# Self attention scores of two heads and their lines in four 32-row tiles, in float32

## The chip, the cores and the metric

The kernel runs on one core of one Trainium2 chip. The metric is device time in microseconds (us) of one execution, a median of several runs. The core's engines are TensorE (PE, matrix products), VectorE (DVE), ScalarE (ACT), GpSimd (POOL) and SyncE (SP, which here only issues DMAs). They run side by side and wait for each other through semaphores.

## The reference, cut to what matters

One decoder layer over 8 sequences of 256 tokens and width 256, all in float32.

```python
def attn(x, ...):                                 # 16 heads of 16
    q, k, v = split(x @ Wqkv.T + bqkv)
    write = exterior(x_prev @ W1w.T, x @ W2w.T)   # 6 numbers a head, unit length
    read  = exterior(x @ W1r.T, x @ W2r.T)
    Jw = write @ J6
    M = cumsum(Jw[..., :, None] * Jw[..., None, :], axis=tokens)
    bias = abs((read @ M) @ Jw.T) * bias_scale    # a 256 x 256 matrix a head
    p = softmax(causal(q @ k.T * 16 ** -0.5 + bias))
    return (p @ v) @ Wout.T + bout
def xattn(x, ctx, ...):                           # 16 heads of 64, context width 192
    q = x @ w_q;  k, v = split(ctx @ w_kv)
    return (softmax(q @ k.T * 64 ** -0.5) @ v) @ w_out + b_out
def ffn(x, ...):                                  # 32 experts, 4 a token, 256 slots each
    w, e = top_k(softmax(x @ gate_w.T), 4)        # weights made to sum to 1
    routed = sum(w * expert_e(x))                 # silu(x @ g) * (x @ u) @ down
    return routed + (silu(x @ sg) * (x @ su)) @ shared_down
x = layernorm(x + attn(x))
x = layernorm(x + xattn(x, ctx))
x = layernorm(x + ffn(x))
```

## The kernel before, in words

The program is written out pass by pass. A pass is a list of steps (`schedule`), and each engine walks the same list and does its part of every step, so this list is the order of the work on every engine. There is a lead pass, a first pass, six middle passes, an end pass and a last pass; then a loop over the 32 experts, and a final sum with the last norm. A middle pass holds three sequences at once: the cross attention of one, then the self attention of the next, and beside that, slot by slot, the projections and lines of the one after. The tables `beside_next`, `beside_self` and `own` say which step stands behind which slot.

In the cross attention a step `cross` works out the scores of two heads (L723, 64 rows of the array each, side by side) and a step `attend` turns the probabilities (L738) and multiplies them with the values (L767). Then `turn_heads` transposes the queries and keys of the self attention, and the 21 self slots follow: slot n works out the scores of head n, turns the probabilities of head n-3 (L635) and, in every other slot, multiplies two heads with their values (L650). ACT takes the absolute value of the line product (L989), DVE adds it to the scores and finds the row minimum of what is negated (L1319), ACT takes the exponentials (L961). Behind the slots come the values' projection, the output projection (L669), the norm, the transposes of x1 (L699) and the queries of the cross attention (L709).

Before the change the self scores are bfloat16 products of split numbers: q and k are each cut into parts (`pieces`; ACT makes the wide ones, L996 and L1000, DVE the rests), six parts of 16 stand in 96 rows, and one product over 96 rows (L618) gives the score. The lines are split likewise by POOL (`line_split`), six parts of 6 in 36 rows (L627). A product with the identity adds the causal mask (L620). `turn_heads` therefore transposes 64 + 32 bfloat16 tiles (L597, L600). The keys and values of the cross attention (L679, L688) take the context's 192 rows as 2 x 96. The shared expert of a sequence (L806, L814, DVE's `shared_up`) runs in the pass in which its routing is chosen.

Banks of PSUM go round in three rings: three for results that DVE takes (`d_free`, `d_ready`), three for ACT (`a_free`, `a_ready`), two for sums over several steps. A product waits until the bank's last content has been taken. Each engine works strictly through its own queue.

Of the kernel before, what the change touches and what calls it, by code (L numbers as in the profile page):

```python
# [45 lines left out]
CP = C // 2  # L46
# [7 lines left out]
PARTS = 6  # L54
# [12 lines left out]
def schedule(kind):  # L67
# [4 lines left out]
    if lead:  # L72
        return ([("gl", 0), ("proj", 0), ("proj", 1), ("take_gl", 0), ("lines", 0), ("lines", 1), ("lines", 2), ("norms", 0),
                 ("take_proj", 0), ("wide1", 0), ("wide1", 1), ("take_proj", 1), ("wide1", 2), ("wide1", 3), ("vproj", 0),
                 ("rest1", 0), ("rest1", 1), ("rest1", 2), ("rest1", 3)] + [("keys", c) for c in range(4)] +
                [("wide2", 0), ("take_v", 0), ("wide2", 1), ("rest2", 0), ("rest2", 1), ("wide2", 2), ("wide2", 3),
                 ("rest2", 2), ("rest2", 3), ("outer", 0), ("outer", 1), ("moment", 0), ("split", 1), ("take_moment", 0),
                 ("moment", 1), ("take_moment", 1), ("split", 0)])
# [3 lines left out]
    beside_next = {1: [("lines", 0)], 2: [("lines", 1)], 4: [("lines", 2)],  # L82
                   5: [("norms", 0)], 9: [("proj", 0), ("take_proj", 0)], 10: [("wide1", 0)],
# [3 lines left out]
                   19: [("moment", 1), ("take_moment", 1), ("split", 0), ("wide2", 2)], 20: [("wide2", 3)]}  # L87


    beside_self = {1: [("out2", 0)], 3: [("out2", 1)], 5: [("out2", 2)], 7: [("out2", 3)], 8: [("norm2", 0)],  # L90
                   10: [("norm2", 1)], 13: [("x2t", 0)], 14: [("shared", 0)], 15: [("gate", 0)], 16: [("choose", 0)],
                   18: [("choose", 1)]}


    own = {16: [("keys", 0), ("keys", 1)], 17: [("sums", 0)], 18: [("keys", 2)], 19: [("turn_out", 0)]}
    if cross_part:
        steps.append(("vals", 2))
        for n in range(CROSS_SLOTS):
            steps.append(("cross", n))
            if n == 0:  # L100
                steps.append(("vals", 3))
            steps.append(("attend", n))
    if not self_part:
        return steps + [("out2", q) for q in range(4)] + [("norm2", 0), ("norm2", 1), ("x2t", 0), ("gate", 0), ("choose", 0), ("choose", 1),
                        ("place", 0), ("shared", 0), ("place", 1), ("silu", 0), ("shared", 1), ("place", 2)]
# [3 lines left out]
    for n in range(SELF_SLOTS):  # L109
        steps.append(("self", n))  # L110
        if next_part:
            steps += beside_next.get(n, [])
# [3 lines left out]
    tail = [("vproj", 0), ("outputs", 0), ("take_v", 0), ("out", 0), ("vals", 0), ("norm1", 0), ("vals", 1), ("place", 0),  # L116
            ("queries", 0), ("keys", 3), ("queries", 1), ("rest2", 0), ("rest2", 1), ("rest2", 2), ("rest2", 3), ("place", 1), ("silu", 0), ("shared", 1), ("place", 2)]
    steps += [k for k in tail if (cross_part if k[0] in ("keys", "place", "silu", "shared") else
                                  next_part if k[0] in ("vproj", "take_v", "rest2") else True)]
# [1572 lines left out]
```

## Time and profile before

| | us |
|---|---|
| median of 3 runs | 1083.82 |
| lowest, highest | 1082.84, 1086.91 |
| the profiled execution | 1083.51 |
| its span, first to last instruction | 1081.7 |
| PE busy in the span | 939.0 |
| DVE, ACT, POOL busy | 703.1, 526.5, 352.8 |

The profile is taken from one execution. "Busy" is the time in which an engine has an instruction at work; matmuls overlap in PE's pipeline, so their busy times add up to more than they cost in a row. The chain of waits follows the work that ended last back from the end: each piece is the time that a group of instructions adds to that chain. Float32 matmuls appear as two instructions each; float32 transposes as one. "PEclk" is the clock that was granted to PE, as a share of 2.4 GHz.

### The profile page before, as it was taken

Reading aid. Unit: us, or ns where it says so; the run is one execution under the profiler, and the core shown is the slowest. Engines: PE = TensorE matmul, PEld = TensorE weight load, DVE = VectorE, ACT = ScalarE, POOL = GpSimd, SP = SyncE. Lnnn points to the kernel's source line nnn. Section 1 sums busy time; section 2 is a strip of 40 time slices with the busy share of each in tenths; the row PEclk is TensorE's granted clock in tenths of the full one; section 3 lists DMA queues with packets and bytes.
Section 4 is the critical chain, followed back from the end, with each engine's and each line's share of the span. In section 5 each row is a group of like instructions: output and inputs, shape, how many; then the busy total and the mean of one; then the engine's idle time right before and its main releaser. Section 6 shows DMA issues by size and latency. Waiting matters only on the chain.

```text
span 1081.7 us, 18010 instructions
## 1 busy us (share of the span) xinstructions
PE 939.0 (87%) x6227; PEld 671.6 (62%) x6227; DVE 703.1 (65%) x2133; ACT 526.5 (49%) x1589; POOL 352.8 (33%) x361
## 2 busy tenths in 40 slices
PE   3798999999999999999999999999999973999700
PEld 2555676767675767676667666676667652888600
DVE  6467577767777767877687768776865553333267
ACT  1365567356735672667357736763673421223200
POOL 1432004250534143323423151425001405377701
PEclk9779999999999999999999999999999995999955
DMA  9940000010011001000100020001000015689373
GB/s 291 412 189 20 8 2 1 21 47 2 1 35 33 2 2 44 23 2 1 59 9 1 1 66 2 2 1 56 2 1 10 31 53 163 206 286 298 116 280 117
DMA packets 48678, 78.31 MB, mean 72 GB/s; under 512 B 7488, under 2 KB 37504, under 8 KB 48400
## 3 DMA queue, kind: packets, MB, share of 16 engines
q1 hardware_dynamic: 38096, 51.98, 14.7%
q0 software_dynamic: 8192, 16.82, 4.4%
q10 hardware_dynamic: 2304, 8.39, 2.2%
q8 instruction: 51, 0.84, 0.4%
q14 instruction: 35, 0.29, 0.1%
HBM read 41.48 MB, written 35.72 MB: 71 GB/s over the span
## 4 chain that ended last, share of the span: by engine, by line
PE 69%; DVE 12%; POOL 6%; issue 5%; ACT 5%; DMA 3%; ACTq 0%; POOLq 0%; DVEq 0%; SPq 0%
PE bank L723 6%; PE bank L679 5%; PE bank L778 5%; PE bank L767 5%; PE bank L709 5%; PE bank L635 5%; PE bank L738 4%; PE bank L650 4%; POOL by_token L1150 3%; PE bank L627 3%; PE bank L597 2%; PE bank L566 2%; PE bank L618 2%; ACT prpt L970 2%; DVE nm L1374 2%
## 5 line engine op out<-in xcount | busy, mean ns | idle before, releaser
L1095 POOL TENSOR_TENSOR rn<-ss,powers 128x64 f32<-128x64 f32 x8 | 84.6, 10574 | 259.6 <-DVE ss L1281 259.6
L970 ACT ACTIVATE prpt<-bank,nm 128x256 f32<-128x256 f32 x256 | 117.7, 472 | 80.1 <-DVE nm L1374 80.1
L1374 DVE TENSOR_REDUCE nm<-bank 128x2 f32<-128x512 f32 x128 | 82.2, 683 | 58.4 <-PE bank L723 58.4
L961 ACT ACTIVATE prpt<-abnl,nm 128x128 f32<-128x128 f32 (+1 forms) x256 | 113.7, 447 | 4.9 <-DVE nm L1319 4.2
L1319 DVE CUSTOM_DVE_ANT_0 abnl<-abnl,bank,nsgn 128x128 f32<-128x128 f32 (+1 forms) x256 | 95.0, 411 | 0.9 <-issue 0.3
L989 ACT ACTIVATE abnl<-bank 128x384 f32<-128x384 f32 x128 | 62.1, 485 | 59.1 <-PE bank L627 58.8
L723 PE MATMUL bank<-kt,abnl 64*128 64x256 f32 x512 | 72.6, 401 | 13.0 <-ACT prpt L970 12.9
L1537 DVE COPY prpt<-bank 128x512 f32<-128x512 f32 x128 | 81.7, 679 | 0.0
L635 PE MATMUL bank<-cst,prpt 128*128 128x128 f32 x384 | 70.3, 294 | 3.5 <-DVE nm L1319 2.8
L723 PEld LDWEIGHTS bank<-kt,abnl 64*128 64x128 f32 x512 | 45.2, 186 | 45.2 <-ACT prpt L970 36.3
L738 PE MATMUL bank<-cst,prpt 128*128 128x128 f32 x512 | 71.7, 280 | 0.9
L1118 POOL DMA_INDIRECT slots<-x,slot_i x64 | 62.6, 978 | 22.7 <-issue 22.7
L738 PEld LDWEIGHTS bank<-cst,prpt 128*128 128x128 f32 x512 | 54.7, 141 | 24.4 <-ACT prpt L970 20.8
L679 PE MATMUL bank<-ct,wkv_s 96*128 96x256 f32 x256 | 63.4, 399 | 5.1 <-DVE wq_s L1526 5.1
L1123 POOL DMA_INDIRECT owners<-ids,slot_i x64 | 61.3, 957 | 19.5 <-issue 19.5
L767 PE MATMUL bank<-prpt,v 128*64 128x256 f32 x512 | 67.6, 390 | 0.0
L1150 POOL DMA_INDIRECT by_token<-kt,hp x64 | 62.4, 974 | 14.9 <-issue 14.8
L906 PE MATMUL bank<-o,prpt 128*128 128x256 f32 x256 | 62.7, 389 | 1.2 <-DVE o L1575 1.2
L778 PE MATMUL bank<-wo_s,o 128*128 128x256 f32 x256 | 60.9, 383 | 0.9 <-DVE o L1168 0.9
L688 PE MATMUL bank<-wkv_s,ct 96*128 96x512 f32 x128 | 59.7, 599 | 0.0
L679 PEld LDWEIGHTS bank<-ct,wkv_s 96*128 96x128 f32 x256 | 48.9, 198 | 14.7 <-issue 8.2
L709 PE MATMUL bank<-x1t,wq_s 128*128 128x256 f32 x256 | 56.7, 379 | 0.8 <-DVE x1t L1368 0.8
(213 smaller groups left out, 1990.2 us busy)
## 6 DMA issues: line engine op xcount, KB each, us to landing
slots<-zero SPq DMA_DIRECT2D x16, 512.0 KB, 5.8
by_token<-zero SPq DMA_DIRECT2D x16, 512.0 KB, 5.8
prpt<-wgu SPq DMA_DIRECT2D x32, 256.0 KB, 3.3
qks<-wdn SPq DMA_DIRECT2D x32, 128.0 KB, 3.6
abnl<-slots SPq DMA_DIRECT2D x16, 256.0 KB, 3.9
wall_s<-slots SPq DMA_DIRECT2D x16, 256.0 KB, 4.2
prpt<-by_token ACTq DMA_DIRECT2D x8, 512.0 KB, 5.3
xp<-xT SPq DMA_DIRECT2D x8, 256.0 KB, 3.1
```

What stands on the lines that cost most here:

```text
L635: mm = pe.transpose(o[:, c * P:(c + 1) * P], pr[:, h % RING, c * P:(c + 1) * P], ident)
L679: mm = pe.matmul(o[:, c * T:(c + 1) * T], wkv_s[:, k, (2 * n + c) * P:(2 * n + c + 1) * P], ct[:, k, :], start=(k == 0), stop=(k == 1))
L709: mm = pe.matmul(o[:, c * T:(c + 1) * T], wq_s[:, k, (2 * n + c) * P:(2 * n + c + 1) * P], x1t[:, k, :], start=(k == 0), stop=(k == 1))
L723: mm = pe.matmul(o[m][:, j * T:(j + 1) * T], qt[r, p, j * P:(j + 1) * P], kt2[r, p, :], start=True, stop=True)
L738: mm = pe.transpose(o[:, i * T + j * P:i * T + (j + 1) * P], pr[:, h % RING, j * T + i * P:j * T + (i + 1) * P], ident)
L767: mm = pe.matmul(o[m * XD:(m + 1) * XD, p % 2 * T:(p % 2 + 1) * T], v2[:, i, h * XD:(h + 1) * XD], pt[:, h % RING, i * T:(i + 1) * T], sta ...
L778: mm = pe.matmul(o[:, j * D:(j + 1) * D], o2t[:, k, j * P:(j + 1) * P], wo_s[:, k, :], start=(k == 0), stop=(k == 7))
L961: ins = nc.scalar.activation(pr[:, h % RING, cols], nl[:, h % RING, cols], ACT.Exp, bias=nm[:, h % RING, j:j + 1], scale=-1.0, accum_out=r ...
L970: ins = nc.scalar.activation(pr[:, h % RING, j * T:(j + 1) * T], o[:, j * T:(j + 1) * T], ACT.Exp, bias=nm2[:, h % RING, j:j + 1], scale=1 ...
L1150: pool.indirect_dma_start(out=by_token[:, :], out_offset=bass.IndirectOffsetOnAxis(ap=own_now[:, 2 * s + c:2 * s + c + 1], axis=0), in_=ye ...
L1319: ins = nc.vector.tensor_tensor_reduce(out=nl[:, h % RING, cols], in0=ab[:, h % RING, cols], in1=o[:, cols], scale=nsgn[:, HEAD[h]:HEAD[h] ...
L1374: nc.vector.tensor_reduce(nm2[:, h % RING, :], bank[u.a_bank("s", h)][:, :].rearrange("p (j t) -> p j t", j=TT), X, ALU.max, negate=True). ...
```

## The change

The scores of a pair of heads and their two line products are now float32 products in four tiles of 32 rows each: head 2p in rows 0 to 15, head 2p+1 in rows 32 to 47, their lines in rows 64 to 69 and 96 to 101. The buffer `stage` holds q and lines (and k and lines) of a pair side by side in 128 columns, zero elsewhere, so that one float32 transpose turns a pair. The bfloat16 splits on ACT, DVE and POOL go. A self slot holds two heads, and there are 10 slots. The keys and values of the cross attention take the 192 rows as 3 x 64 and split the columns over two 64-row tiles; half of the values are taken by DVE instead of ACT. The shared expert of all sequences moves into the last pass and uses ACT's Silu; its input is `base_all`, which now also takes the place of `x2`. The first experts' weights stand in `stage`.

```diff
-S_STEPS, X_STEPS, N_STEPS, SPLIT_STEPS = 4, 23, 7, 8
+S_STEPS, X_STEPS, N_STEPS = 4, 21, 7
-CROSS_SLOTS, SELF_SLOTS = PAIRS + 2, H + 5
+CROSS_SLOTS, SELF_SLOTS = PAIRS + 2, PAIRS + 2
...
+    own = {8: [("keys", 0), ("sums", 0)], 9: [("turn_out", 0), ("keys", 1)]}
     if cross_part:
-        steps.append(("vals", 2))
         for n in range(CROSS_SLOTS):
             steps.append(("cross", n))
             if n == 0:
-                steps.append(("vals", 3))
+                steps += [("vals", 1), ("take_vals", 0)]
             steps.append(("attend", n))
     if not self_part:
...
+        steps += [("xs", 0), ("xs", 1)] + [("out2", q) for q in range(4)]
+        steps += [("norm2", 0), ("up", 0), ("norm2", 1), ("x2t", 0), ("gate", 0), ("choose", 0), ("up", 1), ("xs", 2),
+                  ("choose", 1), ("place", 0), ("place", 1), ("hidden", 0), ("hidden", 1)]
+        for b in range(2, B):
+            steps += [("up", b), ("down", b - 2)] + [("xs", b + 1)] * (b + 1 < B - 1) + [("hidden", b)]
+        return steps + [("down", B - 2), ("down", B - 1), ("place", 2)]
...
+    tail = [("vproj", 0), ("outputs", 0), ("choose", 1), ("take_v", 0), ("out", 0), ("vals", 0), ("norm1", 0), ("place", 0),
+            ("queries", 0), ("moment", 1), ("take_moment", 1), ("queries", 1), ("place", 1), ("place", 2)]
```

On PE, the head transposes, the scores of a pair, and the keys and values of the cross attention:

```diff
+                def turn_heads(m):
...
+                    for w in range(2):
+                        o = (d_free if w else a_free)("t", w, m)
+                        for g in range(2):
+                            for j in range(TT):
+                                mm = pe.transpose(o[:, g * T + j * P:g * T + (j + 1) * P], stage[:, w, j, 2 * m + g, :], ident)
+                        mm.then_inc(d_ready if w else a_ready, 1)
...
+                def scores(p):
+                    act_took("t", 0, p // 2)
+                    vec_took("t", 1, p // 2)
+                    ox = d_free("x", 2 * p), d_free("x", 2 * p + 1)
+                    oy = a_free("y", 2 * p), a_free("y", 2 * p + 1)
                     for j in range(TT):
                         cols = slice(0, P) if j == 0 else slice(P, 3 * P)
+                        for f in range(2):
+                            r = slice(32 * f, 32 * f + DH)
+                            pe.matmul(ox[f][:, cols], st_q[r, p, j * P:(j + 1) * P], keys_turned[r, p, 0:(j + 1) * P],
+                                      start=(j == 0), stop=False)
+                        for f in range(2):
+                            r = slice(64 + 32 * f, 64 + 32 * f + 6)
+                            mm = pe.matmul(oy[f][:, cols], st_q[r, p, j * P:(j + 1) * P], keys_turned[r, p, 0:(j + 1) * P],
+                                           start=True, stop=True)
...
                 def keys(n):
...
+                        cols = slice((2 * n + c) * P, (2 * n + c + 1) * P)
+                        for k in range(CC):
+                            for f in range(2):
+                                r = slice(f * XD, (f + 1) * XD)
+                                mm = pe.matmul(o[f][:, c * T:(c + 1) * T], wkv_s[r, k, cols], ct[r, k, :],
+                                               start=(k == 0), stop=(k == CC - 1))
...
                 def vals(n):
+                    free, ready_sem = (d_free, d_ready) if n else (a_free, a_ready)
...
+                            mm = pe.matmul(o[f][:, :], ct[r, k, n * P:(n + 1) * P], wkv_s[r, k, 512:1024],
+                                           start=(k == 0), stop=(k == CC - 1))
...
                     elif name == "self":
-                        if n < H:
+                        if n < PAIRS:
                             scores(n)
-                        if 0 <= n - 3 < H:
-                            turn(n - 3)
-                        if 0 <= n - 6 < H and n % 2 == 0:
-                            values(n - 6)
+                        if 1 <= n <= PAIRS:
+                            turn(2 * n - 2)
+                            turn(2 * n - 1)
+                        if n >= 2:
+                            values(2 * n - 4)
```

On ACT, a self slot:

```diff
                     elif name == "self":
+                        if n < PAIRS:
+                            for h in (2 * n, 2 * n + 1):
+                                nc.scalar.activation(ab[:, h % RING, :], ready("y", h)[:, 0:384], ACT.Abs
+                                                     ).then_inc(a_done, 1)
+                        if 1 <= n <= PAIRS:
+                            h = 2 * n - 2
+                            nc.scalar.copy(pt[:, h % RING, 0:384], ready("pt", h)[:, 0:384]).then_inc(a_done, 1)
+                        if n < PAIRS:
+                            exps(2 * n)
+                            exps(2 * n + 1)
```

On POOL, the lines into the staging buffer:

```diff
-                    elif name == "split":
...
+                    elif name == "stage":
+                        pool.wait_ge(outer_done, 2 * u.n + 1)
+                        for c in range(2):
+                            pool.tensor_copy(by_pairs(stage[:, 1, :, :, :].rearrange("p j g n -> p (j g) n"), 64, 6, c),
+                                             by_heads(lraw[:, :, :], c)).then_inc(lines_ready, 1)
```

On DVE, the second half of the shared expert:

```diff
+                def shared_down(b):
+                    dve.wait_ge(scattered, 16 * TT * K * (b + 1))
+                    base = base_all[:, b, :, :].rearrange(flat)
+                    tt(base, ready("down", b)[:, :], base, ALU.add).then_inc(d_done, 1)
```

The order of PE's instructions before, in two self slots of a middle pass (scores of one head, mask, lines, then the transposes of an earlier head and, in the first, the values of two heads):

```order
L618 MATMUL bank0<-kt2,v2 128x128
L620 MATMUL bank0<-mask_s,ident_b 128x128
L618 MATMUL bank0<-kt2,v2 128x256
L620 MATMUL bank0<-mask_s,ident_b 128x128
L627 MATMUL bank4<-lkt,lqt 128x128
L627 MATMUL bank4<-lkt,lqt 128x256
L635 MATMUL bank1<-cst,prpt 128x128 x3
L650 MATMUL bank7<-prpt,v 32x256 x2
L650 MATMUL bank7<-prpt,v 32x128 x2
```

And the same place after, one slot of two heads (kt2 and v2 hold the turned keys and queries; L585 are scores, L589 lines, L595 the mask, L603 the transposes, L618 the values):

```order
L585 MATMUL bank0<-kt2,v2 128x128
L585 MATMUL bank1<-kt2,v2 128x128
L589 MATMUL bank4<-kt2,v2 128x128
L589 MATMUL bank5<-kt2,v2 128x128
L585 MATMUL bank0<-kt2,v2 128x256
L585 MATMUL bank1<-kt2,v2 128x256
L589 MATMUL bank4<-kt2,v2 128x256
L589 MATMUL bank5<-kt2,v2 128x256
L595 MATMUL bank0<-mask_s,ident_b 128x128 x2
L595 MATMUL bank1<-mask_s,ident_b 128x128 x2
L603 MATMUL bank3<-cst,prpt 128x128 x3
L603 MATMUL bank2<-cst,prpt 128x128 x3
```

Four products to four banks now follow one another, the masks come behind all of them, and the transposes of two heads stand in one run.

PE between the transposes of x1 and the second cross scores, before (L699 the transposes, L679 keys, L709 queries, L814 the shared expert's second half, L688 values, L723 cross scores):

```order
L699 MATMUL bank<-cst,x 128x128 x4
L679 MATMUL bank<-ct,wkv_s 128x256 x4
L709 MATMUL bank<-x1t,wq_s 128x256 x16
L814 MATMUL bank<-shdn_s,sgh 128x256 x2
L688 MATMUL bank<-wkv_s,ct 128x512 x2
L723 MATMUL bank<-kt,abnl 128x256 x4
L688 MATMUL bank<-wkv_s,ct 128x512 x2
L723 MATMUL bank<-kt,abnl 128x256 x4
```

and after (L675, L557 and L558 the moments of the lines, L685 queries, L699 cross scores, L663 values):

```order
L675 MATMUL bank<-cst,x 128x128 x4
L557 MATMUL bank<-oo,ones 128x288
L558 MATMUL bank<-oo,cst 128x288
L557 MATMUL bank<-oo,ones 128x288
L558 MATMUL bank<-oo,cst 128x288
L685 MATMUL bank<-x1t,wq_s 128x256 x16
L699 MATMUL bank<-kt,abnl 128x256 x4
L663 MATMUL bank<-wkv_s,ct 128x512 x6
L699 MATMUL bank<-kt,abnl 128x256 x4
```

Between the queries and the first cross scores nothing is left, and the moments stand where keys stood.

PE in the last pass, from the routing products to the experts, before (L797 routing, L823 to L826 the places of the tokens, L806 and L814 the shared expert, L897 the first expert):

```order
L797 MATMUL bank<-gate_s,x2t 128x32 x4
L823 MATMUL bank<-before,ones_b 128x32
L826 MATMUL bank<-chosen,before_b 128x32
L823 MATMUL bank<-before,ones_b 128x32
L825 MATMUL bank<-chosen,ones_b 128x32
L826 MATMUL bank<-chosen,before_b 128x32
L806 MATMUL bank<-x2t,shgu_s 128x256 x4
L814 MATMUL bank<-shdn_s,sgh 128x256 x2
L897 MATMUL bank<-cst,abnl 128x128 x8
```

and after, up to the second of eight sequences (L773 routing, L791 and L799 the shared expert, L781 its transposes, L808 to L811 the places):

```order
L773 MATMUL bank<-gate_s,x2t 128x32 x4
L791 MATMUL bank<-mr,shgu_s 128x256 x4
L781 MATMUL bank<-cst,base_all 128x128 x4
L808 MATMUL bank<-before,ones_b 128x32
L811 MATMUL bank<-chosen,before_b 128x32
L808 MATMUL bank<-before,ones_b 128x32
L810 MATMUL bank<-chosen,ones_b 128x32
L811 MATMUL bank<-chosen,before_b 128x32
L791 MATMUL bank<-x1t,shgu_s 128x256 x4
L799 MATMUL bank<-shdn_s,oo 128x256 x2
L781 MATMUL bank<-cst,base_all 128x128 x4
```

A first half and four transposes of the shared expert moved ahead of the places, and the rest of eight sequences' work stands between the places and the first expert.

## Rows read from the trace of the kernel before

**Rows 1.** The page's head: span and instructions.
```profile
span 1081.7 us, 18010 instructions
```

**Rows 2.** Busy time by stage; the columns are named in the first line.
```profile
core 0: us, PE busy (x) PEld busy (x) DVE busy (x) ACT busy (x) POOL busy (x), PEclk, DMA share, GB/s
57.99:100.52 42.53, 38.21 (x243) 21.37 (x242) 30.68 (x128) 30.09 (x97) 15.29 (x8) 0.84 0.21 84
431.34:536.32 104.98, 101.82 (x714) 71.57 (x714) 77.59 (x239) 61.62 (x190) 34.72 (x32) 1.00 0.06 18
470.57:518.88 48.31, 47.84 (x319) 32.46 (x318) 37.10 (x152) 33.33 (x107) 15.86 (x9) 1.00 0.00 1
844.63:916.50 71.87, 47.45 (x280) 31.93 (x280) 36.82 (x89) 20.90 (x77) 21.36 (x25) 0.82 0.24 69
```

**Rows 3.** Chain of waits, a middle pass: start, us, engine, result, line, count.
```profile
442.01 1.06 PE bank L723 x8
443.08 1.02 PE bank L738 x8
...
462.63 3.70 PE bank L597 x64
...
466.59 1.95 PE bank L600 x32
...
500.66 1.92 PE bank L806 x8
...
505.56 3.65 PE bank L679 x16
...
518.88 1.98 PE bank L669 x8
...
524.51 0.66 PE bank L699 x4
...
526.90 6.91 PE bank L709 x32
533.81 0.86 PE bank L814 x4
534.67 1.72 PE bank L688 x4
```

**Rows 4.** Timeline of PE, the first two self slots: start, us, engine, line, operation.
```profile
470.57 0.22 PE L618 MATMUL bank<-kt,v 96*128 96x128 bf16 x1
...
471.88 1.35 PE L778 MATMUL bank<-wo_s,o 128*128 128x256 f32 x5
```

**Rows 5.** Chain of waits in a self slot and behind it.
```profile
475.56 1.73 PE bank L778 x8
...
497.02 0.89 ACT prpt L961 x4
497.91 0.39 ACT abnl L989
...
499.37 0.52 PE bank L635 x3
499.88 0.77 PE bank L650 x8
```

**Rows 6.** Groups by line: ACT's copies of the queries; busy us, mean ns.
```profile
L1012 ACT COPY abnl<-bank 128x512 f32<-128x512 f32 x32 | 18.7, 585 | 38.5 <-PE bank L709 38.5
```

**Rows 7.** Timeline of PE at the end of the lead pass.
```profile
48.58 3.74 PE L597 MATMUL bank<-ident_b,qks 128*96 128x128 bf16 x64
```

**Rows 8.** Timeline of the last pass: slot numbers on DVE, the first expert on PE.
```profile
897.77 0.17 DVE L1469 CAST slot_i<-fd 128x8 uint32<-128x8 f32 x1
...
916.53 2.03 PE L897 MATMUL bank<-cst,abnl 128*128 128x128 f32 x8 [12.25 <-DMA abnl<-slots]
```

More of the change, by code:

```diff
@@ L115, in schedule @@
         steps += [k for k in own.get(n, []) if cross_part or k[0] != "keys"]
[L116 to L119, printed above, removed]
-    return steps
-def turned(w):
-    return [("t", w, n) for n in range(2 * TT if w < 2 else TT)]
+        if next_part:
+            steps += beside_next.get(n, [])
+    tail = [("vproj", 0), ("outputs", 0), ("choose", 1), ("take_v", 0), ("out", 0), ("vals", 0), ("norm1", 0), ("place", 0),
+            ("queries", 0), ("moment", 1), ("take_moment", 1), ("queries", 1), ("place", 1), ("place", 2)]
+    steps += [k for k in tail if (cross_part if k[0] in ("choose", "place") else
+                                  next_part if k[0] in ("vproj", "take_v", "moment", "take_moment") else True)]
+    return steps
 def plan(steps):
@@ L176, in plan @@
             d.append(("lg",))
-        elif name == "shared" and n == 0:
-            a += [("sg", 0), ("sg", 1)]
-        elif name == "shared":
-            d.append(("sh",))
+        elif name == "up":
+            a.append(("up", n))
+        elif name in ("xs", "down"):
+            d.append((name, n))
         elif name == "place" and n == 0:
@@ L331, in build @@
         slot_i = sb("slot_i", [P, TT * K], U32)
-        sge, sgg, sgu, sgr = (o2[:, 0, n * T:(n + 1) * T] for n in range(4))
-        sgh = sb("sgh", [P, T])
+        xst = [x1t] + [mr[:, :, :, :].rearrange("p a n c -> p (a n c)")[:, 0:2 * T].rearrange("p (k t) -> p k t", k=2)]
+        sil, hid = (oo[:, j, 0:2 * T].rearrange("p (s t) -> p s t", s=2) for j in range(TT))
         base_all = sb("base_all", [P, B, TT, D])
@@ L620, in scores @@
-                        mm = pe.matmul(o[:, 2 * j * P:(2 * j + 1) * P], ident_b[:, :], mask_s[:, h, :],
-                                       start=False, stop=True)
-                    mm.then_inc(d_ready, 1)
-                    o = a_free("y", n)
-                    rows = slice(64 * (h % 2), 64 * (h % 2) + PARTS * 6)
-                    for j in range(TT):
-                        cols = slice(0, P) if j == 0 else slice(P, 3 * P)
-                        mm = pe.matmul(o[:, cols], lqt[rows, h // 2, j * P:(j + 1) * P],
-                                       lkt[rows, h // 2, 0:(j + 1) * P], start=True, stop=True)
@@ L631, in turn @@
+                    for f in range(2):
+                        for j in range(TT):
+                            mm = pe.matmul(ox[f][:, 2 * j * P:(2 * j + 1) * P], ident_b[:, :], mask_s[:, HEAD[2 * p + f], :],
+                                           start=False, stop=(j == TT - 1))
+                        mm.then_inc(d_ready, 1)
                 def turn(h):
@@ L1023, in part_a @@
                                            ).then_inc(share_ready, 1)
-                    elif name == "shared" and n == 0:
-                        o = ready("sg", 0)
-                        nc.scalar.activation(sge[:, :], o[:, 0:T], ACT.Exp, scale=-1.0)
-                        nc.scalar.copy(sgg[:, :], o[:, 0:T]).then_inc(a_done, 1)
-                        nc.scalar.copy(sgu[:, :], ready("sg", 1)[:, 0:T]).then_inc(a_done, 1)
                     elif name == "choose" and n:
@@ L1308, in moment @@
                         mr[:, 2 * j:2 * j + 2, :, :].rearrange("p a n c -> p (a n) c"), X, ALU.add))
-                    ins = tt(lraw[:, 0, hs, :], rm[:, hs, :], absb[:, :].unsqueeze(2).to_broadcast([P, H, 6]), ALU.mult)
+                    for c in range(2):
+                        ins = tt(by_pairs(stage[:, 0, j, :, :], 64, 6, c), by_heads(rm[:, hs, :], c),
+                                 by_heads(absb[:, :].unsqueeze(2).to_broadcast([P, H, 6]), c), ALU.mult)
                     if j == TT - 1:
```

371 lines of the change are left out of this document (152 added, 219 removed), and 3 rows, old and new, of the table beside_next.

## The prediction

> **What bounds the kernel now.** The profiled execution took 1083.5 us, 1.8 more than its span [rows 1], and lies 0.3 below the median of the three runs, 1083.8; the sum is made against it. First I read busy time by stage [rows 2]. Six passes of the middle repeat one pattern: the one from 431.34 lasts 104.98, TensorE (PE) is busy for 101.82 of it and holds the full clock (granted 1.00). In its self attention stage PE is busy for 47.84 of 48.31 while DVE and ACT stand at 37.10 and 33.33. Then I read the chain of waits of that pass [rows 3]: from one start of the cross scores to the next it is nearly all PE, piece after piece, with DVE and POOL on it only where layer norm is worked out. So a middle pass costs what PE's instructions cost in a row, and I price instructions by their step in that chain and not by their busy time, which counts the pipeline's tail. The two ends differ: the first self stage has PE busy for 38.21 of 42.53 at clock 0.84, the last pass 47.45 of 71.87.
>
> **Prices.** A float32 matmul is two instructions. The queries, 32 of them with 256 columns, take 6.91 [rows 3]: 0.216 each, a "beat". The cross scores, L723, put two 64-row tiles side by side: eight such instructions take 1.06, which is four beats (0.86) and 0.20 for entering and leaving the tiling. So two row tiles run fully abreast. Eight float32 transposes of 128 columns take 1.02: 0.108 each and 0.16 to start. 512 columns take 1.72 / 4 = 0.43.
>
> **The change in a middle pass, on PE.**
> Head transposes: 3.70 + 1.95 = 5.65 for 96 in bfloat16 [rows 3]; now 32 in float32, 32 x 0.108 + 0.16 = 3.6. Saved 2.0.
> Scores: two heads take 1.31, from 470.57 to 471.88 [rows 4]. Now two heads and their two line products are 16 instructions in four tiles; if all four run abreast that is two beats of 128 and two of 256 columns, 0.65, plus 0.20, plus four mask products at 3.70 / 64 = 0.058, plus 0.1 to get back to the whole array: 1.18. Saved 0.13 for each of eight pairs, 1.0. The trace holds no four row tiles, so I bound this: two at a time cost 1.30 for the group, one after another 2.59. I take four abreast, since the nearest row, L723, shows no loss from one tile to two.
> That choice meets a rule of the Trainium skill, "TensorE: Matmul & The Clock Gate", section "Measured speedup vs the span model": four row tiles gained 3.07, not 4. By that the group is 2.59 / 3.07 = 0.84, an estimate, and 64 groups add 12; no run here shows four row tiles yet.
> Keys of the cross attention: 32 instructions in 96-row tiles, 16 of which take 3.65 [rows 3], so 7.3; now twice 24 instructions in two 64-row tiles, each 12 beats + 0.20 = 2.79. Saved 1.7.
> Values of the cross attention: four calls of 1.72, three on the chain and the fourth inside a wait for ACT; now two calls of 6 x 0.43 + 0.20 = 2.78, one on the chain and one in that wait. Saved 5.16 - 2.78 = 2.4.
> Shared expert: 1.92 + 0.86 = 2.8 leaves the pass [rows 3].
> Sum 9.9. ACT and DVE lose the bfloat16 splits, POOL the line splits; in this stage they were beside PE, so I count nothing. Their cover matters for the waits that come in.
>
> **New waits in that pass.** (a) Behind the queries the shared expert's second half and a value call used to run while ACT took the last query copy, 0.585 [rows 6]. Now the cross scores follow at once: 0.7 late. (b) From the end of the output projection (518.88 + 1.98) to the transposes of x1 at 524.51 the norm takes 3.65 [rows 3]; two value calls filled 3.44 of it, now one fills 2.78 and the routing products a little: 0.5 late. The expert choice that now stands on DVE ahead of this norm has PE's second key call (2.79) and the value projection to hide in; behind it on DVE are the copies that feed the norm. If that cover fails, 1 to 2 are added. (c) A slot now holds two heads. Its loop through ACT and DVE is abs 0.39, logits and hand-over 1.07 (from 498.30 to 499.37), two heads of exponentials 2 x 0.89 [rows 5]: 3.24. PE's slot is 1.18 for scores, 6 x 0.108 + 0.16 = 0.81 for transposes, 0.77 for values and 1.73 for a quarter of the output projection (or a projection of like size) where one stands beside: 4.5 in six slots, and 2.8 with some small products in the two others. So PE stays the slower one in six slots and waits a little in two: 0.5. (d) DVE takes two value copies before the third row maximum: 0.3. Together 2.0.
> A middle pass thus gains 7.9, and the pass after the six, which lacks only projections, the same: 7 x 7.9 = 55.
>
> **The ends.** Lead: head transposes start at 48.58 [rows 7] and the first scores at 57.99, 9.4 later, waiting for POOL's splits; now 3.6 and the line projections, which take 2.0 in a middle pass (466.59 + 1.95 to 470.57 [rows 3, 4]): 3.8 saved. First self stage: at 42.53 it is bound by turns of PE, ACT and DVE; eight slots of about 3.5, the loop of (c) with some of DVE's line work behind it, and 6 for the two last slots and the value projection give 34 to 36: 7 saved, with 0 and 10 as bounds. Last pass: seven more shared experts. From the slot numbers (897.77) to the first expert (916.53) PE waited 18.8 for the scatter [rows 8]; the new work there is six first halves of 1.92, eight second halves of 0.86 and transposes, about 20, and starts some 2.5 before the slot numbers. But one transposed copy now stands on DVE ahead of the expert choice, behind a first half (1.92) and four transposes on PE; some of that falls into time in which PE waited, and I let the scatter start 1.5 later: +2 in all, 0 if it all hides, +17 if that work ran at half clock.
> Sum: -55 - 7 - 3.8 + 2 = -64. **1083.5 - 64 = 1020.**
>
> **Rivals.**
> 1. Fewer than four tiles abreast. For: the tiles have few rows and many instructions, 32 with weight loads in 0.65. Against: L723's two tiles cost exactly half. Two at a time adds 0.65 x 8 pairs x 8 passes = 42: 1062. The Trainium skill's 3.07 above would make it 1032.
> 2. The two-head slot runs at the pace of the loop ACT, DVE, ACT with its hand-overs instead of PE's. For: abs of the next pair stands behind both heads' exponentials on ACT, so the loop is serial; DVE has line work and norms in the same slots. Against: 3.24 against 4.5. At 5.0 a slot the self stage is 8 x 5.0 + 9 for its last two slots, 49 against 48.31: all gain there goes, and a pass keeps only head transposes and values less the tail's waits, about 3.2: 7 x 3.2 + 3.8 - 2 = 24, 1060.
> 3. Slower: in the self stage the clock falls to its lower level, 1.2 GHz. For: the first self stage stood at a mean of 0.84 with PE idle for a tenth [rows 2], and the new slots make PE wait in bigger pieces. Against: in the middle passes PE is idle for 0.5 of 48 at 1.00, and my slots leave little more. Some 30 of the stage's 38 of PE work are columns; at half clock they double. Half the stage so slowed costs 15 a pass, 120 in eight: 1140. It decides from 8 a pass on, a little over a quarter of the stage.
>
> **How the numbers follow.** My forecast has 0.62; 1000 to 1040 is its own range. Better than it, under 990, 0.08: with waits (a) to (d) absent and the first self stage 10 shorter the sum is 7 x 9.9 + 10 + 3.8 = 83, 1000, and if the 0.20 of each pair's tiling hid as well, 64 x 0.2 = 13 more, 987. Rival 1 has 0.10, rival 2 0.12, rival 3 0.08. The range 990 to 1062 leaves out the 0.08 below, rival 3 and the tails of rivals 1 and 2, in all under 0.2. A difference under 0.5% (5.4) cannot be told from none. Faster: 0.62 + 0.08 + 0.10 + 0.12 less 0.03 for sizes of rivals 1 and 2 that end near zero, 0.89. Same 0.03, slower 0.08.
>
> **What would show it.** Right: middle passes of about 97; four tiles' matmuls starting within tens of ns, their group at about 0.85 a pair; head transposes at 3.6; clock 1.00 in the self stage; PE's waits there under 2 a pass; the first expert within 5 of the slot numbers plus 18.8. Wrong: a group of 1.3 or more; ACT or DVE releasing PE in most slots; a granted 0.5 in a middle pass; experts held by PE's shared work. A middle pass over 102 us would say that the sum by chain steps is not the time.

## The result and the profile after

The changed kernel takes 1058.01 us (median of 6 runs, 1053.32 to 1059.57) against 1083.33 for the kernel before in the same measurement: ratio 0.9768, 95% interval 0.9747 to 0.9789. It is faster by 25, where 64 were forecast; the time lies inside the range of 990 to 1062, near its upper end. The profiled execution is the fastest of the six, 1053.3, so its trace shows 30 of gain and not 25; what the others spent more isn't in it.

The head of its page, to be set beside [rows 1]:

```profile
span 1051.4 us, 18507 instructions
```

I cut both spans at the same places: the first head transposes, the first self scores, each first cross score, and POOL's first scatter by token, from which the end takes 146.2 before and 145.8 after. The table is worked out from first starts in the timelines; the last column anticipates the version with two mended places (label both, below).

| stretch, us | before | forecast | after | difference | mended |
|---|---|---|---|---|---|
| start to head transposes | 48.58 | 0 | 42.47 | -6.1 | 42.57 |
| to the first self scores | 9.41 | -3.8 | 5.75 | -3.7 | 5.75 |
| first pass, to cross scores | 58.43 | -7 | 55.24 | -3.2 | 53.96 |
| six middle passes | 629.9 | -47 | 612.3 | -17.6 | 588.7 |
| end pass | 98.29 | -7.9 | 90.93 | -7.4 | 90.94 |
| last pass, to the scatter by token | 90.91 | +2 | 98.91 | +8.0 | 91.15 |
| from there to the end | 146.2 | 0 | 145.8 | -0.4 | 146.9 |

The end pass, which has the same cross and self work as a middle pass and only lacks the projections and lines of a next sequence, gained what was forecast. The middle passes kept a little over a third of theirs, and the last pass lost four times what was allowed for it. The profile is kind to it: in five other traces with the same last pass, of runs below, that stretch took 100.6 to 102.2. Busy time by stage, in the columns of [rows 2]: a middle pass, its self stage, two stretches inside that, and the last pass up to the first expert:

```profile
511.28:613.54 102.26, 95.28 (x725) 65.66 (x726) 70.66 (x236) 51.22 (x175) 28.92 (x24) 0.98 0.07 21
548.25:597.71 49.46, 45.48 (x389) 30.00 (x389) 33.33 (x153) 28.01 (x97) 12.20 (x4) 0.97 0.01 1
568.00:573.60 5.60, 3.19 (x31) 1.67 (x31) 2.35 (x12) 2.18 (x8) 3.31 (x2) 1.00 0.00 0
573.60:577.00 3.40, 3.40 (x11) 1.57 (x10) 1.36 (x8) 1.86 (x8) 0.00 (x0) 0.50 0.01 2
806.73:888.82 82.09, 70.09 (x400) 51.14 (x400) 46.80 (x109) 22.36 (x81) 27.06 (x30) 0.96 0.28 84
```

PE, busy for 101.82 of 104.98 before, now is idle for 7.0 of 102.26. 2.4 of that lie in one place, in the third row, and behind it the clock stands at 0.50 (1.2 of 2.4 GHz, "half clock" below) for 3.4 us. The chain of waits goes through the same place (start, us, engine, result, line, count):

```profile
542.54 3.64 PE bank L569 x32
...
560.05 10.59 POOL rn L1065
...
573.02 0.52 PE bank L603 x3
```

Before, no POOL step stood on that chain between the head transposes and the self stage's end; some of its pieces are in [rows 3] and [rows 5]. Now a power of 128 x 64 elements (rn, the norms of the next sequence's lines, 10.59 us) is on it in every middle pass. The end pass has the last norm in the same slots, but no next sequence and so no such power, and it gained what was forecast. The timeline says how it came there (start, us, engine, line, operation, the idle time ahead of it and what ended that):

```profile
560.05 10.59 POOL L1065 TENSOR_TENSOR rn<-ss,powers 128x64 f32<-128x64 f32 x1 [30.35 <-DVE ss L1256]
570.63 0.69 POOL L1077 TENSOR_TENSOR rv<-va,powers 128x2 f32<-128x2 f32 x1
...
566.12 0.17 DVE L1327 TENSOR_SCALAR va<-mv 128x2 f32<-128x2 f32 x1
...
571.35 0.74 DVE L1332 TENSOR_SCALAR base_all<-y,mv,rv 128x256 f32<-128x256 f32 x2 [3.16 <-POOL rv L1077]
572.00 0.88 DVE L1136 TENSOR_TENSOR stage<-bank,bias_s 128x128 f32<-128x128 f32 x4
...
573.02 0.52 PE L603 MATMUL bank<-cst,prpt 128*128 128x128 f32 x3 [2.41 <-DVE stage L1136]
```

DVE asks POOL for the small power of the last norm (rv) at 566.1. POOL is in the large one until 570.6. DVE goes on to `norm2` 1, which needs rv, and stands there for 3.16. Behind it in DVE's queue is the copy that frees a bank for PE's next transposes. So PE waits 2.41 for a norm with which the scores have nothing to do. The kernel before had both powers in the same order on POOL, back to back, and DVE did not wait:

```profile
480.66 10.59 POOL L1095 TENSOR_TENSOR rn<-ss,powers 128x64 f32<-128x64 f32 x1 [31.30 <-DVE ss L1281]
491.24 0.69 POOL L1109 TENSOR_TENSOR rv<-va,powers 128x2 f32<-128x2 f32 x1
...
492.49 0.73 DVE L1355 TENSOR_SCALAR x<-y,mv,rv 128x256 f32<-128x256 f32 x2
```

rv was there at 491.93 and used at 492.49: 0.56 to spare. The step that starts the large power stood behind slot 5 and the one that uses rv behind slot 10. With ten slots of two heads, the table of what stands beside a slot was cut anew, to slots 2 and 4, and that distance shrank. Between the end of the lines' sums (ss), which starts POOL's power, and the use of rv lay 12.1 (480.39 to 492.49); now DVE gets there after 8.4 (559.78 to 568.19), and POOL needs 11.5 for both powers.

### The profile page after: what moved, and what is told of

Its sections match the earlier page's. It is cut to its first block, busy times and chain, and to the rows that moved or that the text cites. A ratio compares the mean times of both kernels' runs of the same rounds, so it can differ in the third digit from the quotient of the medians.

```text
span 1051.4 us, 18507 instructions
## 1 busy us (share of the span) xinstructions
PE 899.7 (86%) x6447; PEld 641.0 (61%) x6447; DVE 659.7 (63%) x2131; ACT 446.2 (42%) x1477; POOL 309.3 (29%) x298
## 4 chain that ended last, share of the span: by engine, by line
PE 53%; POOL 16%; DVE 15%; issue 7%; ACT 5%; DMA 3%; DVEq 0%; ACTq 0%; POOLq 0%; SPq 0%
POOL rn L1065 7%; PE bank L699 7%; POOL by_token L1118 6%; PE bank L685 5%; PE bank L743 5%; PE bank L714 4%; PE bank L585 4%; PE bank L652 4%; PE bank L754 3%; PE bank L569 3%; PE bank L618 2%; DVE abnl L1296 2%; ACT prpt L958 2%; PE bank L539 2%; DVE nm L1351 2%
## 5 line engine op out<-in xcount | busy, mean ns | idle before, releaser
L1296 DVE CUSTOM_DVE_ANT_0 abnl<-abnl,bank,nsgn 128x128 f32<-128x128 f32 (+1 forms) x256 | 91.5, 410 | 0.3
L969 ACT ACTIVATE abnl<-bank 128x384 f32<-128x384 f32 x128 | 55.6, 486 | 72.3 <-PE bank L589 71.2
L699 PE MATMUL bank<-kt,abnl 64*128 64x256 f32 x512 | 72.6, 401 | 12.9 <-ACT prpt L958 8.1
L603 PE MATMUL bank<-cst,prpt 128*128 128x128 f32 x384 | 58.4, 284 | 17.7 <-DVE stage L1136 14.4
L714 PE MATMUL bank<-cst,prpt 128*128 128x128 f32 x512 | 71.7, 280 | 0.9
L699 PEld LDWEIGHTS bank<-kt,abnl 64*128 64x128 f32 x512 | 45.2, 186 | 42.6 <-ACT prpt L958 31.4
L714 PEld LDWEIGHTS bank<-cst,prpt 128*128 128x128 f32 x512 | 54.7, 141 | 24.4 <-ACT prpt L958 19.1
L1086 POOL DMA_INDIRECT slots<-base_all,slot_i x64 | 62.3, 973 | 23.3 <-issue 23.3
L585 PE MATMUL bank<-kt,v 16*128 16x128 f32 x448 | 51.8, 347 | 7.8 <-DVE prpt L1481 4.4
L618 PE MATMUL bank<-prpt,v 128*32 128x256 f32 (+1 forms) x512 | 58.2, 352 | 0.0
L685 PE MATMUL bank<-x1t,wq_s 128*128 128x256 f32 x256 | 56.7, 379 | 0.8 <-DVE x1t L1345 0.8
L603 PEld LDWEIGHTS bank<-cst,prpt 128*128 128x128 f32 x384 | 42.4, 146 | 21.6 <-issue 15.6
```

What stands on the lines that cost most here:

```text
L585: pe.matmul(ox[f][:, cols], st_q[r, p, j * P:(j + 1) * P], keys_turned[r, p, 0:(j + 1) * P], start=(j == 0), stop=False)
L603: mm = pe.transpose(o[:, c * P:(c + 1) * P], pr[:, h % RING, c * P:(c + 1) * P], ident)
L685: mm = pe.matmul(o[:, c * T:(c + 1) * T], wq_s[:, k, (2 * n + c) * P:(2 * n + c + 1) * P], x1t[:, k, :], start=(k == 0), stop=(k == 1))
L699: mm = pe.matmul(o[m][:, j * T:(j + 1) * T], qt[r, p, j * P:(j + 1) * P], kt2[r, p, :], start=True, stop=True)
L714: mm = pe.transpose(o[:, i * T + j * P:i * T + (j + 1) * P], pr[:, h % RING, j * T + i * P:j * T + (i + 1) * P], ident)
L1296: ins = nc.vector.tensor_tensor_reduce(out=nl[:, h % RING, cols], in0=ab[:, h % RING, cols], in1=o[:, cols], scale=nsgn[:, HEAD[h]:HEAD[h] ...
```

## The experiments

Each kernel ran beside the kernel before on the same chip; gains are against the changed kernel run again in that way. They compare measurements in which the kernel before had medians of 1083.0 to 1084.5, so differences of 1 or 2 are not to be read.

**The changed kernel again.**

> The changed kernel once more, beside the variants on the same chip, so that they are compared with it. It stood at 1058.0 (1053.3 to 1059.6) and I expect 1054 to 1060 again, with middle passes of about 102.3 and POOL's power of the line norms (10.6 us a pass) on the chain of waits in each.

1055.69 (1052.78 to 1060.33), ratio 0.976 [0.9734, 0.9786]; middle passes of 102.2 and 102.8, the first one 100.6. This is the mark for the others.

**The last norm's second half one slot later.**

```diff
-    beside_self = {0: [("out2", 0)], 1: [("out2", 1)], 2: [("out2", 2)], 3: [("out2", 3), ("norm2", 0)], 4: [("norm2", 1)],
+    beside_self = {0: [("out2", 0)], 1: [("out2", 1)], 2: [("out2", 2)], 3: [("out2", 3), ("norm2", 0)], 5: [("norm2", 1)],
```

> One step moved: the second half of the last norm of a sequence (DVE's use of POOL's variance) from the slot of heads 8 and 9 to the next slot. Nothing is left out. Theory 1, a stall behind POOL: in the changed kernel DVE stands 3.2 us for a small power that is queued on POOL behind the 10.6 us power of the line norms; PE then waits 2.4, falls to half clock for 3.4 us and loses another 1.7. Then the middle passes fall from 102.3 to about 98.3, no half clock is left in them, and the total falls by 5 x 4.1 + 2.4 = 20 to 25, to about 1035. Theory 2, the pace of the two-head loop through ACT and DVE sets the slots: then nothing that matters has moved, passes stay at 102, total within 4 of the changed kernel.

1033.47 (1030.17 to 1036.84), ratio 0.9536 [0.9511, 0.9562]: 22 less. Middle passes fell to 98.0 and show no half clock. A middle pass, and its self stage, in busy time, then POOL and DVE there:

```profile
497.20:595.21 98.01, 93.45 (x725) 64.99 (x725) 70.70 (x236) 51.26 (x175) 28.92 (x24) 1.00 0.07 21
534.16:579.60 45.44, 43.85 (x390) 29.57 (x390) 33.56 (x154) 28.01 (x97) 12.20 (x4) 1.00 0.01 1
```
```profile
545.97 10.59 POOL L1065 TENSOR_TENSOR rn<-ss,powers 128x64 f32<-128x64 f32 x1 [30.34 <-DVE ss L1256]
556.54 0.69 POOL L1077 TENSOR_TENSOR rv<-va,powers 128x2 f32<-128x2 f32 x1
...
558.40 0.73 DVE L1332 TENSOR_SCALAR base_all<-y,mv,rv 128x256 f32<-128x256 f32 x2
```

POOL's work is unmoved; DVE just comes for it later and waits for nothing. Theory 2, that the two-head loop through ACT and DVE sets the slots, expected 102 and falls.

**The large power earlier instead.**

```diff
-    beside_next = {0: [("lines", 0)], 1: [("lines", 1)], 2: [("lines", 2), ("norms", 0)], 4: [("proj", 0), ("take_proj", 0)],
+    beside_next = {0: [("lines", 0)], 1: [("lines", 1), ("lines", 2), ("norms", 0)], 4: [("proj", 0), ("take_proj", 0)],
```

> The changed kernel with the last line step and POOL's power of the norms one slot earlier; the last norm's second half stays where the changed kernel has it. Nothing is left out. Theory 1 (queue order on POOL): the 10.6 us power then ends some 3.5 to 4 earlier, about when the small power is asked for, DVE no longer stands, and the total falls by 15 to 22, nearly as much as when the norm's step is moved. Theory 2 (it was the norm's step itself that was badly placed, whatever POOL does): no gain, within 4 of the changed kernel's 1056.

1035.55 (1035.21 to 1037.86), ratio 0.9551 [0.9516, 0.9586]: 20 less, with the norm's step where the changed kernel has it.

```profile
556.27 0.73 DVE L1332 TENSOR_SCALAR base_all<-y,mv,rv 128x256 f32<-128x256 f32 x2 [1.10 <-POOL rv L1077]
```

DVE still waits 1.10, PE 0.4 behind it, and passes are 98.6, 0.6 above the other cure. So it is the distance between the two requests to POOL, from whichever side it is made.

**The last pass in another order.**

```diff
-        steps += [("norm2", 0), ("up", 0), ("norm2", 1), ("x2t", 0), ("gate", 0), ("choose", 0), ("up", 1), ("xs", 2),
+        steps += [("norm2", 0), ("up", 0), ("xs", 2), ("norm2", 1), ("x2t", 0), ("gate", 0), ("choose", 0), ("up", 1),
                   ("choose", 1), ("place", 0), ("place", 1), ("hidden", 0), ("hidden", 1)]
         for b in range(2, B):
-            steps += [("up", b), ("down", b - 2)] + [("xs", b + 1)] * (b + 1 < B - 1) + [("hidden", b)]
+            steps += [("xs", b + 1)] * (b + 1 < B - 1) + [("up", b), ("down", b - 2), ("hidden", b)]
```

> The last pass in another order, nothing left out: the turned copy of each sequence for the shared expert is made one step earlier (the third one during POOL's small power), and the expert choice comes directly behind the routing. Theory 1: in the changed kernel the slot numbers came 3.2 us later than before within the pass and the shared expert ran on past the scatter (4.31 us a sequence where PE has 3.0 of work, 1.0 of it a wait for DVE's copy), so that the first expert started 10 later than before in the pass. Then slot numbers come about 3 earlier, a sequence takes 3.1 to 3.3, the first expert starts about 6 to 9 earlier, and the total falls by 5 to 8. Theory 2: the scatter's descriptors on POOL set the first expert anyway: then the gain is that of the slot numbers alone, about 3.

1046.44 (1043.92 to 1049.1), ratio 0.9661 [0.9639, 0.9684]: 9 less, a little over the 5 to 8 expected. In the changed kernel a sequence of the shared expert ran like this, ending at the first expert (L887):

```profile
863.07 0.17 DVE L1447 CAST slot_i<-fd 128x8 uint32<-128x8 f32 x1
...
866.46 1.99 PE L791 MATMUL bank<-mr,shgu_s 128*128 128x256 f32 x8 [1.01 <-DVE mr L1413]
...
870.76 1.99 PE L791 MATMUL bank<-x1t,shgu_s 128*128 128x256 f32 x8 [1.01 <-DVE x1t L1413]
...
888.82 1.07 PE L887 MATMUL bank<-cst,abnl 128*128 128x128 f32 x8 [1.68 <-DVEq L1538]
```

4.30 from one start of L791 to the next, for 3.0 of work: the transposes came last in a round, and PE waited for DVE's copy of them. In the new order:

```profile
859.05 0.17 DVE L1447 CAST slot_i<-fd 128x8 uint32<-128x8 f32 x1
...
861.00 1.89 PE L791 MATMUL bank<-mr,shgu_s 128*128 128x256 f32 x8
...
864.03 1.89 PE L791 MATMUL bank<-x1t,shgu_s 128*128 128x256 f32 x8
...
879.19 1.94 PE L887 MATMUL bank<-cst,abnl 128*128 128x128 f32 x8 [1.87 <-DVEq L1538]
```

A round takes 3.03. Counted from the pass's first cross score, the slot numbers come at 54.1 (56.3 in the changed kernel, 53.1 before) and the first expert at 74.2 (82.1; 71.9).

**Only the earlier copies.**

```diff
-            steps += [("up", b), ("down", b - 2)] + [("xs", b + 1)] * (b + 1 < B - 1) + [("hidden", b)]
+            steps += [("xs", b + 1)] * (b + 1 < B - 1) + [("up", b), ("down", b - 2), ("hidden", b)]
```

> Only one half of the new order of the last pass: the turned copies of the shared expert come a step earlier in the loop over sequences; the expert choice stays late. If the shared expert's run past the scatter sets the first expert, it starts 4 to 6 earlier, and the total falls by 4 to 6, the slot numbers unmoved. If the slot numbers decide by themselves, nothing is gained here and the 9 of the full edit came from the earlier choice.

1051.51 (1050.72 to 1054.12), ratio 0.9712 [0.9682, 0.9742]: 4 less, and the interval just touches that of the changed kernel.

```profile
865.30 0.17 DVE L1447 CAST slot_i<-fd 128x8 uint32<-128x8 f32 x1
...
886.06 1.06 PE L887 MATMUL bank<-cst,abnl 128*128 128x128 f32 x8 [1.68 <-DVEq L1538]
```

The first expert follows the slot numbers by 20.8, not 25.8, and the slot numbers stand where they stood in the pass (56.3). In the traces the first expert thus comes 5.0 earlier in the pass, of the 7.9 that the full edit brings; in the medians it is 4 of 9. So at least a large part of the loss was the shared expert running past the scatter, and the rest goes with the expert choice that had been put behind a copy; how much each is worth stays open. This profile also loses 2.7 in its first middle pass (103.3, with 6.8 us of half clock), which has nothing to do with the edit.

**The order of the products of a pair: two tiles first, then one tile after another.**

```diff
+                    for j in range(TT):
+                        cols = slice(0, P) if j == 0 else slice(P, 3 * P)
                         for f in range(2):
                             r = slice(64 + 32 * f, 64 + 32 * f + 6)
```

That is a loop over the columns of its own for the lines. The other form also takes the loop over the tiles outside:

```diff
-                    for j in range(TT):
-                        cols = slice(0, P) if j == 0 else slice(P, 3 * P)
-                        for f in range(2):
-                            r = slice(32 * f, 32 * f + DH)
+                    for f in range(2):
+                        r = slice(32 * f, 32 * f + DH)
+                        for j in range(TT):
+                            cols = slice(0, P) if j == 0 else slice(P, 3 * P)
...
```

The lines' loops, left out here, are turned in the same way.

> Order of the products of a pair alone: both products of the two score tiles first, then those of the two line tiles, so that only two of the four 32-row tiles can run beside each other. Nothing is left out. If four tiles run abreast in the changed kernel, as its starts 7 ns apart say, a group grows from 0.87 to about 1.5 (0.65 more), 64 groups, plus 35 to 42 where PE is what the slots wait for: about 1090 to 1100, slower than before. If the order does not matter (the engine runs on where a tile is free) or the group is hidden behind ACT and DVE, the total stays within 8 of the changed kernel.

> As the kernel with the two score tiles first, but one tile after another: both products of head 2p, both of head 2p+1, then the two line tiles. With two tiles first the group did not grow (0.88 in the trace), against what I expected. If each tile takes its instructions from a queue of its own, this order costs nothing either: group 0.9, total within 4 of the changed kernel's 1056. If the engine only looks a few instructions ahead, the group grows towards 2.6, by up to 1.7 in 64 groups, and the total goes to 1090 or more.

1055.97 (ratio 0.9744 [0.972, 0.9768]) and 1057.87 (0.9769 [0.973, 0.9807]): no difference from the changed kernel, against what I expected of the first. In the second the program gives both products of head 2p (L585) before any of the other tiles, but the trace shows all four tiles' 128-column products first (L591 are the lines):

```profile
549.68 0.39 PE L585 MATMUL bank<-kt,v 16*128 16x128 f32 x2
549.70 0.39 PE L591 MATMUL bank<-kt,v 6*128 6x128 f32 x2
549.89 0.28 PE L585 MATMUL bank<-kt,v 16*128 16x128 f32 x2
...
550.57 0.40 PE L597 MATMUL bank<-mask_s,ident_b 128*128 128x128 bf16 x4
```

0.89 from the first product to the mask, 0.87 in the changed kernel. It is as though each tile had a queue of its own, in which its four instructions find room. So what I said of engines ahead of the prediction, that each works strictly through its own queue, does not hold for products of PE in different row tiles. The Trainium skill, "TensorE: Matmul & The Clock Gate", section "The mechanism", says that matmuls stay in program order and only weight loads are pulled ahead. This trace doesn't agree where the row tiles differ (starts at 549.68 and 549.70 above), and the unchanged total bears the trace out.

**Both cures together.** The edits of norm2_late and last_order.

> The late norm step and the new order of the last pass together. The two losses lie in different passes, so they should add: 22 + 9 = 31 under the changed kernel, about 1024 to 1026. Were one a cover for the other, the sum would be less: 1030 or more.

1022.01 (1020.65 to 1026.21), ratio 0.9427 [0.9398, 0.9457]: 34 less where the single gains add up to 31, so they add. That this is next to the 1020 that I had forecast for the changed kernel is in part luck: in the table above the middle passes, mended, gain 41 and not 47, and the lead's 6, which I had not forecast, fills the gap.

**The owners' list turned earlier.** `OWN_AT = 1` in place of 3, on top of both cures (label both_own).

> As the one before, and the owners' list is turned behind the second expert and not behind the fourth. With the new last pass the list has landed at about 890 of that profile, PE turns it only at 895.7, and POOL's scatter by token, on the chain that ends last, starts at 896.3. Theory: scatter starts 5 earlier, total 3 to 5 less than the kernel with both edits. Rival: the scatter then runs into the experts' pace (3.0 an expert against 2.6) and the end does not move: within 1.

1019.13 (1015.14 to 1021.2), ratio 0.9402 [0.9373, 0.9431]. With both cures the list was asked for at 863.84 and turned (L922) at 871.71:

```profile
863.84 0.50 SPq L483 DMA_DIRECT2D ones<-owners  x1
...
871.71 0.27 PE L922 MATMUL bank<-cst,ones 64*128 64x64 f32 x1
873.08 1.02 POOL L1118 DMA_INDIRECT by_token<-kt,hp  x1
```

Now PE waits for it, 0.70, and the scatter by token starts right behind:

```profile
859.97 0.50 SPq L483 DMA_DIRECT2D ones<-owners  x1
...
863.34 0.27 PE L922 MATMUL bank<-cst,ones 64*128 64x64 f32 x1 [0.70 <-DMA ones<-owners]
864.70 1.02 POOL L1118 DMA_INDIRECT by_token<-kt,hp  x1
```

From the request to the scatter 9.2 became 4.7. Of these 4.5 the median shows 2.9, but the two intervals overlap; the gain of the total is likely, not shown. From the scatter to the end the profile takes 148.5 where it took 146.9, so part of the 4.5 is lost behind it, as the rival has it.

**Products that keep PE at work in the first pass.** On top of both_own.

```diff
+        WARM_SELF = {1: 3, 2: 1, 3: 1}
...
+                        if u.x is None and n in WARM_SELF:
+                            o = a_free("y", 2 * n)
+                            for _ in range(WARM_SELF[n]):
+                                pe.matmul(o[:, :], ident, wall_s[:, 0, 0:512], start=True, stop=True)
```

> As the one before, and five products into a bank that is overwritten behind them (three ahead of the second self slot of the first pass, one ahead of the third and fourth), where PE waited 1.5 and 0.7 for DVE and the clock fell to half for 7 to 14 us. If PE's idle time brings the half clock there, that stretch goes and the first pass gets 2 to 5 shorter. If the clock is at half for another reason, nothing is gained, and the products cost 0 to 2.

1014.97 (1013.72 to 1017.39), ratio 0.936 [0.9333, 0.9387], the fastest version here and faster than both kernels. The first self stage, of the kernel without these products (label both_own) and then with them:

```profile
45.67:84.50 38.83, 32.77 (x302) 20.19 (x302) 28.53 (x131) 25.30 (x89) 11.49 (x3) 0.91 0.58 229
```
```profile
47.62:86.50 38.88, 35.12 (x314) 20.83 (x314) 28.70 (x131) 25.44 (x89) 11.49 (x3) 1.00 0.60 237
```

Without them 6.8 us of the stage stood at 0.50 (0.91 over the stage). In the one profile with them the half clock is gone (1.00); each of the other eleven traces, the kernel before among them, has 6.8 or 13.7 us of it in that stage. But the stage is as long as without them, not 2 to 5 shorter as expected. The clock gave back little there, or the products cost it again: which, is not shown. The two intervals overlap, and the traces do not explain the 4 by which the medians differ; that stays open.

## Why the prediction was right and wrong

**Prices on PE: right.** Head transposes 3.64 (3.6 forecast), keys 2.79 a call as forecast, and four tiles abreast:

```profile
548.25 0.38 PE L585 MATMUL bank<-kt,v 16*128 16x128 f32 x2
548.27 0.38 PE L589 MATMUL bank<-kt,v 6*128 6x128 f32 x2
...
549.12 0.40 PE L595 MATMUL bank<-mask_s,ident_b 128*128 128x128 bf16 x4
```

The group takes 0.87 with its entry and exit, where 0.85 was forecast; all tiles of a beat start within 20 ns. Rival 1 falls. The Trainium skill's 3.07 for four row tiles ("TensorE: Matmul & The Clock Gate", section "Measured speedup vs the span model") gives 0.84 for this group, an estimate. The trace's 0.87 agrees with it, but as the whole of the group: I had set the 0.20 for entering and leaving on top.

**New waits: (a) and (b) about right, (c) failed.** In the mended middle pass (98.0, 97.1 forecast) PE waits 0.7 ahead of the transposes of x1 (b: 0.5) and 0.7 behind the queries (a: 0.7; engine, line, what it waited for, us in total, times, longest):

```profile
PE bank L675 <- DVE x L1332: 0.7, 1, 0.7
PE bank L699 <- ACT abnl L989: 0.7, 1, 0.7
```

(d), 0.3 ahead of the third row maximum, can't be told apart in the traces. Step (c) said that PE stays the slower one in six slots and waits a little in two, 0.5 in all. For the loop that it priced, this held: slots with output projection beside them took 4.55, 4.5 forecast (starts of two such slots in the changed kernel):

```profile
559.67 0.38 PE L585 MATMUL bank<-kt,v 16*128 16x128 f32 x2
...
564.22 0.38 PE L585 MATMUL bank<-kt,v 16*128 16x128 f32 x2
```

What it left out was POOL. I wrote that POOL only loses its line splits, and that I count nothing beside PE. But the same edit cut the distance between POOL's 10.6 us power and the next thing that DVE wants of POOL, and the row of that power was in the trace before. The prediction weighed what each engine has to do in a slot, and not what stands in front of a request in another engine's queue. It cost 2.4 of waiting a pass, and 1.7 for the clock: 3.4 us at 0.50 in five of six passes. The first middle pass has the same wait without the half clock, and took 100.6. Taking the wait away gave 22 us back, against the 38 by which the time lay above the forecast. Two of the signs of being wrong that I had named thus came: a middle pass over 102, and a granted 0.5 in it.

**Rival 2** gave 1060, next to the measured 1058, for a reason that is not the one: its loop pace of 5.0 a slot was absent (4.55), and moving one norm step by a slot would not have touched it. **Rival 3** happened in small: half clock followed one bigger wait of PE, and did not come without that wait, but it held for 3.4 us a pass and not for half a stage.

**The last pass: mis-sized, +8.0 for +2.** Two terms. The slot numbers, and the scatter behind them, came 3.2 later and not 1.5; 1.1 of the difference is the first half ahead of the choice, which ran at half clock (3.04 on the chain for 1.92). And the 20 of shared work took 26: I summed PE's work and didn't follow the turn PE, DVE, PE inside a round, 1.0 of it a wait. I held the scatter's 18.8 to be cover; it was too short by 7.0, most of it these waits (with the copies earlier it was too short by 2.0). So the third sign came too: experts held by PE's shared work.

**First pass: -3.2 for -7.** The clock stood at 0.50 from 51.4 to 65.0, as it had for 13.7 us in the kernel before; my slots of 3.5 were at full clock. But the clock is only part of it. Among the traces here, first passes of the changed kernel and its variants with 13.7 us of half clock took 55.2 to 55.3, those with 6.8 us 53.7 to 54.3, and the one with none, which has the added products, 53.2. The other part is a term that I had left out: two slots have a projection of the next sequence beside them (L539), as in a middle pass, and took 4.7 and 4.5 and not 3.5, at full clock:

```profile
64.59 0.57 PE L585 MATMUL bank<-o,v 16*128 16x128 f32 x2
...
67.41 1.98 PE L539 MATMUL bank<-wall_s,xp 128*128 128x512 f32 x4
69.33 0.38 PE L585 MATMUL bank<-o,v 16*128 16x128 f32 x2
```

**Lead: -6.1 for 0,** the only gain that I missed. Ahead of the head transposes (48.58) the splits were not beside PE but on the chain of waits: before, it went through ACT's splits (L996, L1000) and between them the keys of the cross attention, partly at half clock:

```profile
23.64 3.04 ACT qks L996 x4
...
28.37 10.18 PE bank L679 x32
...
39.16 2.08 ACT qks L1000 x4
```

After, it goes through POOL's power of the first sequence instead, and neither splits nor keys are on it:

```profile
25.32 10.57 POOL rn L1065
```

POOL's line splits, on the chain behind the start of the head transposes (50.67 to 53.95), belong to the next stretch, where their loss was forecast: -3.7 for -3.8.

## What to carry to other kernels

When slots are cut anew, go through every request to a side engine: the time from asking to using, against all that is queued there in front of it. Here 0.56 us of slack had been hiding a 10.6 us operation, and a step moved by one place in a table was worth 22 us. An in-order engine that waits for a result nobody is in a hurry for stops all that is queued behind it, so the request and the use belong further apart, from either side (20 and 22 us here). And work moved into another engine's wait should be followed round by round: a sum of busy times tells nothing of the turn through a second engine.

## What the runs showed of the hardware

- Products in different 32-row tiles do not keep program order: three orders of the same 16 instructions gave groups of 0.87 to 0.89 and medians of 1055.7 to 1057.9.
- Half clock followed a gap of 2.4 us in PE's work about 0.6 later and held for 3.4 us, in five of six passes (in one of six traces in the other pass too, for 6.8 us); where the gap was taken away it did not come.
- A power of 128 x 64 float32 elements took POOL 10.6 us, one of 128 x 2 elements 0.69.
- Ten float32 matmul instructions of 512 columns, put into PE's waits, went with a clock of 1.00 in the first self stage, in one profile, and left its length as it was; eleven traces without them have 6.8 or 13.7 us at 0.50 there.
